# Two attention stages of a four-layer kernel: the projection of the normed input a slot later, its first piece in two sweeps, and a bias added in two pieces

## The edit

The high part of the normed input leaves ScalarE's slots 5 and 7 for 6 and 8. Its projection goes from slots 8 to 11 to slots 9 to 12, and the projection to V from 12 to 15 to 13 to 16; the evictions and the low parts follow by one slot. The output projection's halves go from slots 5, 7, 16, 17 to 5, 8, 17, 19, and the additions behind them from 9 and 18 to 10 and 19. The first piece of the projection runs in two sweeps: first the eight matmuls that read the high part of the normed input, which wait for hi_a alone, then the four that read the low part. In E the bias is added to the residual in two halves, in slots 4 and 7, and not at once in slot 4.

```diff
@@ -428,35 +428,42 @@
                                 PE.wait_ge(*nrm(NT * (f + 1)))
                             PE.wait_ge(*loO(2 * f + 1 + c2))
                             xpose(raw, fb[c2], c2).then_inc(*xposed.inc())
-                        elif s in (8, 10):
+                        elif s in (9, 11):
                             c2 = s // 2 - 4
                             if c2 == 0:
-                                PE.wait_ge(*lo_a(2 * f + 2))
+                                PE.wait_ge(*hi_a(2 * f + 2))
                                 if f == 0:
                                     PE.wait_ge(*wlo(2))
-                            half_T(wA, aTp, c2, 0, fb[c2])
-                        elif s in (9, 11):
-                            c2 = s // 2 - 4
+                                for k in range(KC):
+                                    for part in range(2):
+                                        PE.matmul(fb[0][:, 0:T], wA[part][:, k, 0:P], aTp[0][:, k, :], start=k == 0 and part == 0, stop=False)
+                                PE.wait_ge(*lo_a(2 * f + 2))
+                                for k in range(KC):
+                                    PE.matmul(fb[0][:, 0:T], wA[0][:, k, 0:P], aTp[1][:, k, :], start=False, stop=k == KC - 1)
+                            else:
+                                half_T(wA, aTp, c2, 0, fb[c2])
+                        elif s in (10, 12):
+                            c2 = s // 2 - 5
                             half_T(wA, aTp, c2, 1, fb[c2]).then_inc(*mmA.inc())
-                        elif s in (12, 14):
+                        elif s in (13, 15):
                             t = s // 2 - 6
                             PE.wait_ge(*loA(2 * f + 1 + t))
                             if f == 0 and t == 0:
                                 PE.wait_ge(*wlo(3))
                             proj_N(fb[t], wv, aTp if first else otherp, t, 0, 2, last=False)
-                        elif s in (13, 15):
-                            t = s // 2 - 6
+                        elif s in (14, 16):
+                            t = s // 2 - 7
                             proj_N(fb[t], wv, aTp if first else otherp, t, 2, 2, first=False).then_inc(*mmV.inc())
 
                     def out_part(o, s):
-                        if s in (5, 16):
-                            t = s // 16
+                        if s in (5, 17):
+                            t = s // 17
                             PE.wait_ge(*(out(2 * o + 1) if t else lo_t(2 * o + 2)))
                             if t == 0:
                                 PE.wait_ge(*(out(2 * o) if o else wlo(4)))
                             proj_N(xb, wo, oTp, t, 0, 2, last=False)
-                        elif s in (7, 17):
-                            t = s // 16
+                        elif s in (8, 19):
+                            t = s // 19
                             proj_N(xb, wo, oTp, t, 2, 2, first=False).then_inc(*om.inc())
 
                     for c in TURNS:
@@ -525,11 +532,13 @@
                                 ins = ACTE.activation(whole[:, k, :], fb[c2][:, c * T:(c + 1) * T], ACT.Identity,
                                                       scale=gamma[:, k:k + 1], bias=beta[:, k:k + 1])
                             ins.then_inc(*ev_x.inc())
+                        elif s in (6, 8):
+                            c2 = s // 2 - 3
                             if c2 == 0 and f:
                                 ACTE.wait_ge(*(mmV if first else mmA)(2 * f))
                             ACTE.wait_ge(*ev_x(2 * f + c2 + 1))
                             ACTE.activation(chunk2(aTp[0], c2), chunk2(whole, c2), ACT.Copy).then_inc(*hi_a.inc())
-                        elif s in (10, 12):
+                        elif s in (11, 13):
                             c2 = s // 2 - 5
                             ACTE.wait_ge(*mmA(2 * f + c2 + 1))
                             if c2 == 0:
@@ -606,16 +615,16 @@
                             c2 = s // 2 - 1
                             DVE.wait_ge(*hiO(2 * f + c2 + 1))
                             evict_lo(fb[c2], c2, bO, loO)
-                        elif s in (6, 8):
+                        elif s in (7, 9):
                             c2 = s // 2 - 3
                             DVE.wait_ge(*hi_a(2 * f + c2 + 1))
                             DVE.tensor_tensor(chunk2(aTp[1], c2), chunk2(whole, c2), chunk2(aTp[0], c2).bitcast(F32),
                                               ALU.subtract).then_inc(*lo_a.inc())
-                        elif s in (11, 13):
-                            c2 = (s - 11) // 2
+                        elif s in (12, 14):
+                            c2 = s // 2 - 6
                             DVE.wait_ge(*hiA(2 * f + c2 + 1))
                             evict_lo(fb[c2], c2, bA, loA)
-                        elif s in (14, 16):
+                        elif s in (15, 17):
                             t = s // 2 - 7
                             DVE.wait_ge(*mmV(2 * f + t + 1))
                             if f >= 2 and t == 0:
@@ -643,13 +652,13 @@
                             DVE.wait_ge(*hi_t(2 * o + c2 + 1))
                             DVE.tensor_tensor(chunk2(oTp[1], c2), as2(ob[c2]), chunk2(oTp[0], c2).bitcast(F32),
                                               ALU.subtract).then_inc(*lo_t.inc())
-                        elif s in (9, 18):
-                            t = s // 18
+                        elif s in (10, 19):
+                            t = s // 19
                             DVE.wait_ge(*om(2 * o + t + 1))
                             if t == 0:
                                 DVE.wait_ge(*ld_xo(o + 1))
-                                if not first:
-                                    DVE.wait_ge(*x_cb(o + 1))
+                            if not first:
+                                DVE.wait_ge(*x_cb(2 * o + t + 1))
                             if first:
                                 DVE.scalar_tensor_tensor(xo[:, t, :], xb[:, :], tg[:, 0:1], xo[:, t, :],
                                                          ALU.mult, ALU.add).then_inc(*out.inc())
@@ -692,10 +701,10 @@
                         for s in range(SLOTS):
                             if 0 <= c - 1 < B and 0 < s <= H:
                                 normalize(c - 1, s - 1)
-                            if c >= 2 and not first and s == 4:
+                            if c >= 2 and not first and s in (4, 7):
+                                t = s // 7
                                 POOL.wait_ge(*ld_xo(c - 1))
-                                POOL.tensor_tensor(xo[:, :, :], xo[:, :, :], cb[:, None, :].broadcast_to([P, NT, D]),
-                                                   ALU.add).then_inc(*x_cb.inc())
+                                POOL.tensor_tensor(xo[:, t, :], xo[:, t, :], cb[:, :], ALU.add).then_inc(*x_cb.inc())
                             if c + 1 < B and s == 11:
                                 norm_rstd(nst, c + 1, agg, nrm, rstd)
```

## The computation

```python
def _L0_xattn_ref(hidden_states, audio_kv, audio_attention_mask, Wq, Wk, Wv, Wo, ln_gamma, ln_beta, gate):
    a = _layer_norm(audio_kv, ln_gamma, ln_beta)
    Q = (hidden_states @ Wq.T).reshape(B, Tt, HEADS, HEAD_DIM).transpose(0, 2, 1, 3)
    K = (a @ Wk.T).reshape(B, Ta, HEADS, HEAD_DIM).transpose(0, 2, 1, 3)
    V = (a @ Wv.T).reshape(B, Ta, HEADS, HEAD_DIM).transpose(0, 2, 1, 3)
    scores = jnp.einsum('bhtd,bhsd->bhts', Q, K) * scale
    scores = jnp.where(mask, scores, jnp.float32(-jnp.inf))
    attn = jax.nn.softmax(scores, axis=-1)
    out = jnp.einsum('bhts,bhsd->bhtd', attn, V)
    out = out.transpose(0, 2, 1, 3).reshape(B, Tt, D)
    return hidden_states + jnp.tanh(gate) * (out @ Wo.T)
...
# _L3_xattn_ref: x = layer_norm(hidden); q from x, k and v from the encoder states, each with a bias;
    out = out @ cproj_w + cproj_b
    hidden = out + residual      # then layer norm, MLP with gelu, residual
```

## The kernel as it stood

| | before |
|---|---|
| time, median of 3 runs | 4469.55 us (4458.15 to 4477.59) |
| the profiled execution's own time | 4466.09 us |
| its span in the profile | 4464.4 us |
| mean granted TensorE clock | 0.929 |
| TensorE matmul busy | 3963.3 us, 89% of the span |
| VectorE busy | 2571.6 us, 58% |
| ScalarE busy | 1775.8 us, 40% |
| GpSimd busy | 2505.8 us, 56% |

### One profiled run, no edit

One profiled execution on the slowest core, in us unless ns is written; L12 is line 12 of the kernel. 1 busy time (PEld: TensorE's weight loads), 2 busy tenths in 40 slices (PEclk: granted clock), 3 DMA queues, 4 the chain that ended last, 5 costly groups with the idle time before them and its releaser, 6 DMA issues. The chain is left out here.

```text
span 4464.4 us, 68950 instructions
## 1 busy us (share of the span) xinstructions
PE 3963.3 (89%) x24992; PEld 3218.6 (72%) x24992; DVE 2571.6 (58%) x5804; ACT 1775.8 (40%) x4451; POOL 2505.8 (56%) x2090
## 2 busy tenths in 40 slices
PE   6899997899789998999987699878888887999999
PEld 5777775798566666666654588667777766899998
DVE  5666665343477778787786466556666663121211
ACT  4666664333122222222222333256666653333332
POOL 3666665111388888888888466547676771111110
PEclk8999999999788888898897799979999998999999
DMA  4444443322245445454444322244444423000000
GB/s 129 120 120 120 121 120 87 132 88 74 72 114 134 117 127 134 117 129 121 134 127 118 95 67 71 66 118 113 114 120 117 117 73 106 20 29 20 29 20 20
DMA packets 312931, 431.54 MB, mean 97 GB/s; under 512 B 69809, under 2 KB 217777, under 8 KB 312593
## 3 DMA queue, kind: packets, MB, share of 16 engines
q1 hardware_dynamic: 305680, 401.96, 34.3%
q0 software_dynamic: 6912, 25.17, 1.4%
HBM read 267.64 MB, written 58.72 MB: 73 GB/s over the span
## 5 line engine op out<-in xcount | busy, mean ns | idle before, releaser
L1326 POOL TENSOR_TENSOR C_V<-C_S,C_rT 128x1024 f32<-128x1024 f32 x256 | 551.7, 2155 | 134.0 <-DVE C_S L1262 133.9
L688 POOL TENSOR_SCALAR A_s<-A_s,A_rsum 128x256 f32<-128x256 f32 x512 | 467.4, 927 | 232.9 <-DVE A_rsum L661 231.2
L688 POOL TENSOR_SCALAR E_s<-E_s,E_rsum 128x256 f32<-128x256 f32 x512 | 471.2, 934 | 225.4 <-DVE E_rsum L661 225.1
L2000 DVE TENSOR_TENSOR F_hp_lo<-F_h,F_hp_hi 128x512 fp32r<-128x512 f32 x128 | 90.0, 704 | 464.5 <-ACT F_hp_hi L1965 464.5
L484 ACT ACTIVATE E_s<-E_s,E_smin 128x256 f32<-128x256 f32 x512 | 257.4, 504 | 207.9 <-DVE E_smin L575 198.6
L484 ACT ACTIVATE A_s<-A_s,A_smin 128x256 f32<-128x256 f32 x512 | 257.4, 504 | 206.5 <-DVE A_smin L575 196.1
L1262 DVE TENSOR_TENSOR_SCAN C_S<-bank,C_K 128x512 f32<-128x512 f32 x256 | 311.5, 1217 | 47.2 <-POOL C_K L1336 34.6
L1251 DVE TENSOR_TENSOR C_V<-C_V,vbank 128x1024 f32<-128x1024 f32 x256 | 308.6, 1206 | 13.2 <-DMA C_V<-act_vT 13.2
L1336 POOL TENSOR_TENSOR C_K<-C_V 128x508 f32<-128x508 f32 x256 | 275.5, 1076 | 50.0 <-DVE C_V L1251 49.9
L988 PE MATMUL bank<-C_V,C_gather 128*32 128x256 f32 x2048 | 186.3, 429 | 73.5 <-DVE C_yT L1270 49.0
L575 DVE CUSTOM_DVE_ANT_0 E_s<-vbank,E_mb 128x256 f32<-128x256 f32 x512 | 194.6, 417 | 65.8 <-PE vbank L374 65.7
(11 more groups left out here) (390 smaller groups left out, 12487.3 us busy)
## 6 DMA issues: line engine op xcount, KB each, us to landing
C_V<-act_vT SPq DMA_DIRECT2D x256, 512.0 KB
A_Qs<-A_QKp_hi SPq DMA_DIRECT2D x128, 128.0 KB, 2.5
A_Ks<-A_QKp_hi SPq DMA_DIRECT2D x128, 128.0 KB, 2.5
E_Ks<-E_QKp_hi SPq DMA_DIRECT2D x128, 128.0 KB, 2.5
E_Qs<-E_QKp_hi SPq DMA_DIRECT2D x128, 128.0 KB, 2.6
A_raw<-in_ctx SPq DMA_DIRECT2D x16, 512.0 KB, 4.0
A_whole<-in_xT SPq DMA_DIRECT2D x16, 512.0 KB, 5.2
A_Qs<-A_QKp_lo SPq DMA_DIRECT2D x64, 128.0 KB, 2.7
```

The source lines that it names most:

```text
L688: POOL.tensor_scalar(sm[h % NS][:, t, :], sm[h % NS][:, t, :], rsum_t[:, t, h:h + 1], None, ALU.mult).then_inc(*normed.inc())
L1326: POOL.tensor_tensor(Vk[N % NV][:, :, :].rearrange("p j (t e) -> p j t e", e=2), Sx[N % NX][:, :, :, None].broadcast_to([P, JQ, TP, 2]), r ...
L2000: DVE.tensor_tensor(hp[n % NH][1][:, :, :], hf[n % 2][:, :, :], hp[n % NH][0][:, :, :].bitcast(F32), ALU.subtract).then_inc(*lo_h.inc())
```

## Measured

Change in run time: -1.0%.

The changed kernel takes 4418.18 us (median of 4 runs, 4414.58 to 4422.27), the kernel before beside it 4466.33 us. The ratio is 0.9898, with a 95% interval from 0.9882 to 0.9915: about 46 us faster.

A forecast was written before the change was run, and what follows sets the result against it. Both attention stages were taken as bound by TensorE, held up by short waits each turn. About 20 us from the bias halves and 22 us from the sweeps, together 42 us, less 5 us for lost slack, gave 4432 us, between 4402 and 4466.

The forecast's parts named there:

- the sweeps: First projection piece, both attention stages: eight of twelve matmuls run ahead of the low part, saving 0.7 us a turn, 22 us.
- the halves of the bias: Bias addition on GpSimd in E: about half of TensorE's wait stays, the rest is covered, saving about 20 us.
- a move that gains: High part on ScalarE: standing behind the exponential of slot 8 was expected to take back some 0.3 us a turn.
- short waits in each turn: TensorE in both attention stages: kept from work by short waits once a turn; the change removes no work, only shortens waits.
- the move by a slot: Low part of the normed input on VectorE: still made behind the softmax of the same slot, the order kept.
- the high part's later slot: High part on ScalarE, now behind the exponential of slot 8: takes back some 0.3 us of each turn's gain.
- the slack at the end of the turn: Between the last copies to the stacks and the next scores: 3.1 us less the landing, nearly gone, costing 5 us.

## Afterwards

### Why the prediction was right

The forecast was 4432 us, 37 us faster; measured were 4418.18 us, about 46 to 48 us faster. The main cause is the two sweeps. With one sweep put back in the changed kernel, the time was 4463.8 us, ratio 1.0005 (0.9991 to 1.0019) to the kernel before: nothing was left of the gain. With the sweeps as the only change the ratio was 0.9931 (0.9915 to 0.9948), some two thirds of it. That the sum came near is in part luck: the sweeps were put too low by 9 us or more, the halves of the bias too high by 5 to 12 us, and a move that gains was counted as a loss.

- **That TensorE is kept from its work by short waits in each turn, and the change only shortens waits: right in the main.** Its waits for the normed input went from 50.3 us to 25.3 us. Its busy time went from 3963.3 us to 3954.5 us, for the same matmuls: in the two profiles about a fifth of the gain came by the granted clock, which the forecast left out. The Trainium skill (Trainium Kernel Development and Optimization, Performance Expectations) calls matmul busy time a bad metric for the distance to the roofline, as matmuls are pipelined. No run here measures that distance; the busy share moved from 89% to 90% while the time fell by 1%. The weight loads' busy share, which the same section recommends, stood at 72% in both. The rows of the waits told where the time was.
- **That the sweeps save 0.7 us a turn, 22 us: right in kind, too small.** They saved about 31 us as the only change (the wait for the normed input fell from 50.3 us to 16.7 us) and 45 us within the change. The second number is larger since the move by a slot, which the forecast took to leave the wait as it is, makes it longer: with one sweep in the moved slots TensorE waited 69.7 us for the low part, 2.2 us a turn and not 1.6. By stage the sweeps alone show in E, some 29 us in one profile. A was 6 us shorter there (1 us in a second profile with the same code in A), though its wait fell by 17 us, as its matmuls took 11 us longer at a lower granted clock.
- **That the halves of the bias save half of the wait for GpSimd, 20 us: nearly in size; the way is another, as far as one profile shows.** In the changed kernel the bias in one piece cost 15 us, and that wait went from 26.4 us to 40.6 us. But in the profile other waits of E shrank meanwhile, and what grew was mostly the matmuls' own time, by some 15 us at a lower granted clock. Nor do the halves have a worth of their own: added to the sweeps in the old slots, the halves gave about 8 us, within the intervals, as 21.5 of 34.7 us passed to the wait for ScalarE's copies.
- **That the high part's later slot costs 0.3 us a turn: this step failed in its sign.** It does cost a wait, 19.2 us in 32 turns. But with the high part put back in slots 5 and 7 of the changed kernel the time was 4446.7 us, 28 us more, since it then stands ahead of ScalarE's copies of the transposed softmax weights, and TensorE's wait for those rose from 14.6 us to 78.2 us. The row for it stood in the waits of before (29.0 us in A) and was not used. It pays mostly in A: with the high part put back the last addition of A started at 775.1 us, in the changed kernel at 752.4 us, while E, from the last store of the stage ahead to its own, took 787.1 us and 780.9 us.
- **That the slack at the end of the turn is nearly gone, for 5 us: seen, its price not settled.** The gap between the last copies' issue and the next scores shrank from 3.06 us to 1.90 us in the turns shown. The scores' wait put down to "issue" rose from 0.6 us to 17.2 us; that this is the copies' landing is argued, not shown. With the output projection in its old slots this wait is 3.9 us, but 23 us of another return, and the time is the same (ratio 0.9907, 0.9881 to 0.9933).

What the moved slots are worth as a whole the times don't settle: sweeps and halves without them gave 0.9913 (0.9895 to 0.9930), all together 0.9898 (0.9882 to 0.9915), and moves and halves without the sweeps gave nothing (1.0005). Single profiles, which differ by 5 us for the same code, put their worth in A: with sweeps and halves alone its last addition started at 769.2 us (764.5 us with the sweeps alone, the same code in A), with the moves too at 752.4 us (757.2 us with the bias in one piece). E took 775.3 us without the moves and 780.9 us with them. Why E doesn't gain by them isn't shown.

### What to carry to other kernels

Where a product is summed over parts that become ready at different times, run the matmuls of the early part first; they are the same matmuls in another order, and here eight of twelve, as the only change, hid two thirds of a wait of 1.6 us a turn. In a pipeline of slots, what an operation is worth depends on what stands behind it in its engine's order: look for the wait that will come next when one is taken away, and price a move by the work that it lets pass as well as by its own delay. Parts of such a change don't add: undone one at a time they cost 45, 28 and 15 us here, 88 us in sum, of a gain of 46 to 48 us. And a list of waits is not yet the time: read the busy time and the granted clock of the stage beside it, which here moved by 10 to 15 us with the same matmuls.

### What the runs showed of the hardware

Halves of an addition on GpSimd took 1.28 us each, 2.56 us together, against 2.37 us in one piece.

The clock granted to TensorE fell behind a long wait. In the turn of E read before the change, the transposition waited 2.41 us for GpSimd; a matmul of the output projection took 0.40 us two slots ahead of it and 0.63 us right behind it, and the granted clock from 3332.5 to 3335.3 us was 0.50 of full speed, the lower of its two levels. In the turn read after the change the wait was 1.13 us, the projection's matmuls behind it took 0.40 us, and the clock stayed at 1.00.

```profile
3325.95 0.40 PE L117 MATMUL bank<-w_L_xattn_cproj_w_hi,E_attT_hi 128*128 128x512 f32 x1
...
3332.53 0.63 PE L117 MATMUL bank<-w_L_xattn_cproj_w_hi,E_attT_hi 128*128 128x512 f32 x1
```

In that turn the wait cost more than its own length. That the wait lowered the clock is read from the order of the rows; no run tests it alone. Over the stage the mean clock of E went from 0.95 to 0.97, its busy time from 672.0 us to 662.4 us for nearly the same matmuls (4963 and 4959 in these stretches). With the bias put back in one piece E was at 0.94 and 677.6 us. The busy times by stretch, E before, E after, and E with the bias in one piece (stretch, its us, busy us of PE, PEld, DVE, ACT, POOL, clock, DMA share, GB/s):

```profile
2913.00:3695.00 782.00, 671.97 (x4963) 552.09 (x4962) 498.75 (x1816) 476.34 (x1439) 521.93 (x558) 0.95 0.43 108
```

```profile
2897.00:3648.00 751.00, 662.40 (x4959) 542.00 (x4958) 498.15 (x1816) 468.32 (x1438) 525.98 (x574) 0.97 0.45 112
```

```profile
2895.00:3665.00 770.00, 677.61 (x4968) 555.58 (x4967) 495.74 (x1815) 470.53 (x1440) 520.68 (x558) 0.94 0.44 110
```

It is not so that fewer waits always bring more clock. In A the two sweeps alone took 17 us from the wait for the normed input, and the clock fell from 0.97 to 0.95, the busy time of the same 4936 matmuls rising from 655.1 us to 666.2 us. A before, and A with the sweeps alone:

```profile
30.00:771.00 741.00, 655.09 (x4936) 543.81 (x4936) 487.08 (x1748) 456.31 (x1368) 480.91 (x542) 0.97 0.46 113
```

```profile
30.00:765.00 735.00, 666.22 (x4936) 550.03 (x4934) 487.88 (x1749) 456.50 (x1368) 480.46 (x542) 0.95 0.46 114
```

These are single profiles, and A's busy time differed by 7 us between two kernels with the same code in A. What decides after which wait the clock falls stays open here.
